# A token tower with expert-choice routing: TensorE's filler matmuls left out of the search of the first half and the steps of its lists

## The diff under test

Calls of `spin` are taken out: the one ahead of the search, those in its rounds (four fillers in each of 12 rounds, three in the last), and those between the steps of the lists, up to the first expert. The fillers ahead of the search (`spin(12, 6)` before the probabilities are turned, and those of the kernel's start) stay. No other instruction is changed. The short branch of the rounds and the order of the rest are as they were.

```diff
-            spin(5, 4)
             for k in range(ROUNDS):
                 total(0, k)
                 if k < ROUNDS - 3:
                     token_rows(k)
-                    spin(4, 4)
                 elif k < ROUNDS - 1:
                     token_rows(2 * k - ROUNDS + 3)
                     token_rows(2 * k - ROUNDS + 4)
-                else:
-                    spin(3, 4)
             thresholds(0)
             total(0, ROUNDS)
             marks(0)
-            spin(2, 4)
             ranks(0)
-            spin(3, 3)
             blocks(0)
-            spin(3, 3)
...
             slots(0)
-            spin(9, 3)
             ranks(1)
-            spin(6, 3)
             blocks(1)
-            spin(3, 3)
             slots(1)
-            spin(3, 3)
             pe.wait_ge(experts_loaded, 5 * 16)
             pe.wait_ge(ones_ready, 1)
             pe.wait_ge(pd_ready, 2)
             pe.wait_ge(blocks_copied, 4)
             gathered(0)
-            spin(2, 3)
             up(0)
```

## The computation

```python
h = _layernorm(h) @ W_router + b_router            # 8192 tokens x 32 experts
Sm = softmax(h)
G_ek, idx_ek = top_k(Sm.T, 256)                    # every expert picks its 256 best tokens
tokens = xf[idx_ek]
up = einsum('gjkh,ghf->gjkf', tok_g, W_up) + b_up  # groups of 4 experts share W_up
Eout = einsum('ekf,efh->ekh', silu(up), W_down) + b_down
y = zeros.at[idx_ek].add(G_ek[..., None] * Eout)   # added to h, the residual
```

## The kernel as it stood

| | |
|---|---|
| median of 3 runs | 430.07 us (426.8 to 433.91) |
| the profiled execution | 425.43 us, span 423.6 us |
| mean granted clock of TensorE | 0.879 |
| busy: PE, DVE, ACT, POOL | 323.5, 266.5, 164.7, 238.0 us |
| chain that ended last | PE 31%, POOL 29%, issue 15%, DVE 12% |
| filler matmuls (L712), as recorded | 91 with one-hots, from 146.6 to 206.0 us; 8 at the start of the kernel |
| a round of the search, from one total (179.69 us) to the next (182.11) | 2.42 us |
| VectorE's three counts in a round (L1658) | 1.41 us on the chain |

### One profiled run, no edit

One profiled execution on the slowest core, in us unless ns is written; L12 is line 12 of the kernel. 1 busy time (PEld: TensorE's weight loads), 2 busy tenths in 40 slices (PEclk: granted clock), 3 DMA queues, 4 the chain that ended last, 5 costly groups with the idle time before them and its releaser, 6 DMA issues.

```text
span 423.6 us, 7336 instructions
## 1 busy us (share of the span) xinstructions
PE 323.5 (76%) x2607; PEld 238.8 (56%) x2617; DVE 266.5 (63%) x918; ACT 164.7 (39%) x321; POOL 238.0 (56%) x223
## 2 busy tenths in 40 slices
PE   7948799999998888788977777886775874866620
PEld 2527368787787645564555555775554753754510
DVE  6999879787878998777898857645433123321010
ACT  4752586555653781232243312243232231331300
POOL 3290185565542200000787877887878787888652
PEclk9985799999999689999999967798789689788865
DMA  5566593000002205740233323232333232333321
GB/s 146 167 209 198 172 331 104 18 0 3 2 2 58 77 11 130 226 149 28 54 42 52 40 46 48 42 52 36 50 42 50 42 44 47 50 42 49 42 24 13
DMA packets 39618, 31.10 MB, mean 73 GB/s; under 512 B 7825, under 2 KB 34871, under 8 KB 39583
## 3 DMA queue, kind: packets, MB, share of 16 engines
q1 hardware_dynamic: 27199, 20.96, 16.5%
q0 software_dynamic: 12384, 9.68, 16.1%
HBM read 18.67 MB, written 11.95 MB: 72 GB/s over the span
## 4 chain that ended last, share of the span: by engine, by line
PE 31%; POOL 29%; issue 15%; DVE 12%; DMA 6%; ACT 3%; SPq 3%; POOLq 0%; DVEq 0%; ACTq 0%
POOL out_dram L696 19%; POOL arC L685 9%; PE ps L801 4%; PE ps L880 4%; PE ps L891 4%; PE ps L881 3%; DMA out_dram<-arC,toki 3%; SPq L570 3%; DMA arC<-rows,rowi 2%; PE ps L936 2%; DVE arB L1658 2%; PE ps L1118 1%; ACT arB L1297 1%; PE ps L820 1%; PE ps L1128 1%
## 5 line engine op out<-in xcount | busy, mean ns | idle before, releaser
L696 POOL DMA_INDIRECT out_dram<-arC,toki x64 | 102.7, 1605 | 28.2 <-issue 17.3
L685 POOL DMA_INDIRECT arC<-rows,rowi x64 | 66.5, 1039 | 30.2 <-issue 18.3
L1118 PE MATMUL ps<-arC,arA 128*128 128x256 f32 (+1 forms) x192 | 65.5, 479 | 15.1 <-ACT arC L1350 15.0
L1784 DVE TENSOR_SCALAR arC<-ps,arC 128x128 f32<-128x128 f32 x64 | 19.5, 345 | 89.1 <-PE ps L1128 83.5
L1128 PEld LDWEIGHTS ps<-arA,arC 128*128 128x128 f32 (+1 forms) x384 | 61.1, 236 | 6.0 <-issue 2.8
L1358 ACT ACTIVATE arC<-ps,bup 128x256 f32<-128x256 f32 (+1 forms) x96 | 43.4, 473 | 49.7 <-PE ps L1118 49.1
L1128 PE MATMUL ps<-arA,arC 128*128 128x128 f32 (+1 forms) x384 | 59.7, 317 | 0.8 <-DVE arC L1784 0.8
L1118 PEld LDWEIGHTS ps<-arC,arA 128*128 128x128 f32 (+1 forms) x192 | 36.3, 208 | 29.3 <-ACT arC L1350 23.1
L1350 ACT ACTIVATE arC<-ps 128x256 f32<-128x256 f32 x32 | 12.3, 384 | 79.7 <-PE ps L1105 79.7
L1658 DVE SCALAR_TENSOR_TENSOR arB<-arB,cand 128x288 bf16<-128x288 f32 x84 | 39.2, 516 | 1.0
L655 POOL TENSOR_TENSOR arB<-arB,rq 128x512 f32<-128x512 f32 x18 | 18.8, 1043 | 33.5 <-issue 21.6
(11 more groups left out here) (285 smaller groups left out, 666.7 us busy)
## 6 DMA issues: line engine op xcount, KB each, us to landing
out_dram<-arC SPq DMA_DIRECT2D x16, 256.0 KB, 2.8
arA<-in_w_up SPq DMA_DIRECT2D x1, 1364.0 KB
arA<-in_w_down SPq DMA_DIRECT2D x1, 1360.0 KB
arA<-factors SPq DMA_DIRECT2D x6, 216.0 KB
rows<-arB SPq DMA_DIRECT2D x1, 1024.0 KB
arC<-rows,rowi POOLq DMA_INDIRECT x64, 2.6
out_dram<-arC,toki POOLq DMA_INDIRECT x64, 3.3
arA<-factors SPq DMA_DIRECT2D x6, 144.0 KB
```

The costliest lines, as they stand in the source:

```text
L685: pool.indirect_dma_start(xg[:, e % 4, h, :], None, table, bass.IndirectOffsetOnAxis(ap=rowi[:, 2 * e + h:2 * e + h + 1], axis=0))\
L696: pool.indirect_dma_start(out, bass.IndirectOffsetOnAxis(ap=toki[:, 2 * n + h:2 * n + h + 1], axis=0), eo[:, n % 4, h, :], None, compute_o ...
L1118: mm(ps[0:n, 1 + k, 0:CAP], wup[:, e // GS, k * P:k * P + n], xgT[:, e % 2, :], start=True, stop=True).then_inc(up_ready, 1)
```

## Expected

The bound was a loop in which VectorE counts, TensorE totals and VectorE derives the next digit. Costs of 5.5 us less 1.2 back gave some 4, taken as 3 since not all coincide: 433 us, range 427.5 to 440.

## Timing with the edit

New time over old: 1.0164, so slower.

With the fillers out the kernel takes 434.18 us (median of 4 runs, 431.51 to 434.73); the kernel before, beside it, 428.44 us. The ratio is 1.0164, with an interval of 1.0122 to 1.0205: some 7 us slower by the ratio and 5.7 by the medians, clear of the noise. The ratio compares the fast runs alone, and one run before (433.91 us, over 1.5% above the fastest) counts in the median only. The profiled execution has a span of 432.9 us and is the slowest of its four; that of before has 423.6. So the pair of traces shows 9.3 us, of which about 7 are the change's.

The account below looks back on a forecast made before the run.

Parts of the forecast that it names:

- The mechanism: Search and lists: without fillers TensorE is busy about 1.3 us of a 2.42 us round, so its clock falls to 1.2 GHz.
- The slowdown of the matmuls: At half clock the same six matmuls take 2.92 us instead of 1.46.
- pass the delay on: Behind the first expert, GpSimd's chain of gathers and scatters sets the end and passes on what it started late; no size.
- the clock would rise again when the slower matmuls fill the engine: In the search, after its fall, the clock was expected to recover as slower matmuls fill TensorE; no size.
- the two rounds with two table blocks: Search: one of these rounds, 2 us at full clock and 4 at half, outlasts VectorE's 2 us, costing 1.5 us.
- it would fall again in the steps of the lists: After recovering in the search, the clock was expected to drop once more in the lists' steps; no size.
- The totals: Search: TensorE's adding up of VectorE's counts takes 0.2 to 0.4 us more in about half of 15 rounds, 2 us.
- Marks, ranks and slots: Steps of the lists after the search: about 1 us more at the lower clock.
- The first expert's up and down: First expert's matmuls: 3 us more at half clock, less some slack, counted as 1 us.
- The 1.2 us to be got back: At most 1.2 us saved: fillers ahead of one search total (0.81 us) and ahead of the first ranks (0.38 us).
- four costs: Totals 2 us, a round with two table blocks 1.5, marks, ranks and slots 1, first expert 1: sum 5.5.

## Review

### Why the prediction was right, and where its terms were not

The prediction said that the fillers buy no time of their own, that without them TensorE's clock falls to 1.2 GHz, and that this costs some 4 us, taken as 3: 433 us in a range of 427.5 to 440. The kernel takes 434.18 us, 1.0164 times the kernel before (1.0122 to 1.0205), some 7 us more. The mechanism was right. The cost was put too low, at 3 us instead of some 7 (5.7 by the medians), and the time still came out within 1.2 us in part by luck: the forecast was counted from 430.07 us, and beside the changed kernel the one before took 428.44.

- The main cause is TensorE's clock, and it is shown. With the fillers out the granted clock is 0.50 from 156 to 192 us and from 196 to 216 us, where it was 1.00; with the same filler instructions left in place, cut from 512 to 32 columns, the clock is 0.50 from 156 to 188 and from 196 to 212 us and the first scatter comes 5.8 us late, as with none (5.85). The Trainium skill, "TensorE: Matmul & The Clock Gate", in "Part 1: The HAM clock gate", says that the throttled state is the default and that activity releases it; these traces agree in that the clock is at 0.50 without the long fillers and at 1.00 with them.
- The slowdown of the matmuls was read rightly: the first expert's six up matmuls took 2.93 us instead of 1.56, and the table matmuls of 128 columns started 107 ns apart (twelve in 1.28 us, from 188.05 to 189.33 us), where they started 56 ns apart before (0.67 us for twelve). By the Trainium skill, "TensorE: Matmul & The Clock Gate", in "Wait — 56ns, not 53.3ns?", such matmuls start 106.7 ns apart when cold and 55.6 when warm; the traces agree.
- The loss has two parts, each shown alone. With only the fillers of the search out the ratio was 1.0075 (1.0045 to 1.0104), with only those of the lists out 1.0062 (1.0025 to 1.0099). At the first scatter they are 2.24 and 3.04 us, together 5.3 of the whole's 5.85. From there GpSimd's gathers and scatters hold about half of the chain of waits (49% before and 47% after, counted from 220 us) and pass the delay on, as predicted.
- That the clock would rise again when the slower matmuls fill the engine did not hold for most of the search. From 156 to 192 us the slow matmuls kept TensorE busy 1.57 us or more in all but one window of 2 us (that one 1.25), and the clock stayed at 0.50. It rose only in the two rounds with two table blocks, where TensorE had no gap. That it would fall again in the steps of the lists held.
- The totals were put at 0.2 to 0.4 us more in half of the 15 rounds, 2 us. A slow total costs 0.21 us of a round (2.63 instead of 2.42) where VectorE does nothing but the search, but the rounds ahead of the ninth total cost nothing: the eighth block of table matmuls waits for a store of table rows, in every kernel, and the 1.18 us that TensorE waited there before took them in. With the fillers out only behind that block the search lost as much after it (1.92 us) as with all of its fillers out (1.90). What was left is 4 rounds, 0.9 us.
- Of the two rounds with two table blocks one was expected to outlast VectorE, by 1.5 us. Together they took 2.0 us more (6.82 instead of 4.85), as both ran mostly at half clock. In the kernel with only the search's fillers out they took 0.95 us more: the clock came back a round sooner, with the same instructions up to there.
- Marks, ranks and slots were put at 1 us; from the thresholds to the first gather it was 0.46 us more (10.55 instead of 10.09), as most of the wait between the steps is VectorE's.
- The first expert's up and down were put at 3 us more, less some slack, so 1 us, and the stage cost 2.5: from the first gather to the first scatter 14.03 us instead of 11.49. This term missed by the most. The slack was not there: before, the scaled rows were ready as GpSimd ended its eighth gather, and it waited 0.30 us; after, 2.95. Nor did the path lead through down. TensorE issues the rank matmuls of the next group of experts between up and down, and VectorE works on those ranks before it scales the first expert's rows. VectorE began on them 2.60 us later than before, counted from the first gather, and scaled the rows 2.1 us after that in both kernels, while down had ended at 210.79 us before and at 217.56 us after, ahead of the scaling both times. Of the 2.60 us the up matmuls are 1.37, the stretch behind them to the last rank matmul 0.89. The timeline of VectorE before and, below, after:

```profile
209.49 0.69 DVE L1732 TENSOR_SCALAR arB<-ps 128x512 bf16<-128x512 f32 x1 [0.39 <-PE ps L1049]
...
211.56 0.60 DVE L1784 TENSOR_SCALAR arC<-ps,arC 128x128 f32<-128x128 f32 x2
```

```profile
216.00 0.69 DVE L1720 TENSOR_SCALAR arB<-ps 128x512 bf16<-128x512 f32 x1 [2.45 <-PE ps L1049]
...
218.06 0.60 DVE L1772 TENSOR_SCALAR arC<-ps,arC 128x128 f32<-128x128 f32 x2
```

- The 1.2 us to be got back, where a filler stood ahead of work that was ready (0.81 us ahead of one total of the search, 0.38 us ahead of the first ranks), came to nothing. The filler ahead of the ninth total is gone, but the table block ahead of it is slower by as much (1.78 us instead of 1.01 and 0.81 of fillers). With the fillers out only behind that block, and so full clock up to there, the 0.8 us did come. The 0.38 us ahead of the ranks were no cost: VectorE's scan, which the ranks need as well, was waiting for ScalarE's copy of the marks to the same moment. The timeline of VectorE before:

```profile
194.14 0.75 DVE L1715 CAST arB<-ps 128x256 bf16<-128x256 f32 x2 [0.18 <-PE ps L1027]
195.13 0.42 DVE L1724 TENSOR_TENSOR_SCAN arB<-cb,arB 128x128 bf16<-128x128 bf16 x1 [0.23 <-ACT arB L1326]
```

So the terms measured 0.9 us (late totals), 2.0 (rounds with two table blocks), 0.5 (marks to slots) and 2.5 (first expert), nothing back, sum 5.9 at the first scatter. The prediction had 2, 1.5, 1 and 1, less 1.2, which is 4.3, and then took 3. That its four costs add up to 5.5, close to the 5.9 measured, is luck, as they were off both ways; taking 1.2 us off and then going down to 3 was wrong.

What stays open: of the 7 us of the ratio about 1 lies behind the first scatter. From it to the end it takes 211.1 us before, 214.0 in the changed kernel's profile, and 210.6 to 212.0 in the four others. The clock comes and goes in the loop of the experts in every kernel. It was 0.50 from 228 to 240 us after the change and 1.00 there before, but over the whole stretch its mean is about the same (0.84 from 224 us on, 0.83 from 218 us on before); no run here tells whether the change has a hand in that 1 us.

### What to carry to other kernels

A filler that costs nothing where it stands can hold up the clock for the stages behind it: price its removal by the matmuls on the path at half clock, those of the next stage and those that stand between its steps included, and not by the fillers' own time. A slower engine costs nothing ahead of a point where all wait for something else (here a store), so find that point first. The slack of the first item of a pipeline is read at the engine that waits for it, and a chain that names a filler names only who came last.

### What the runs showed that was not expected

- The low clock holds at a load as high as that of the high clock: with the fillers of the search out TensorE showed 27.49 us busy of 32 at 0.50, with those of the lists out, in the same stretch, 26.60 us at 1.00. Busy time as the profile shows it did not tell which of the two it would be.
- Without the fillers of the lists the clock fell at 193.5 us, just ahead of the marks (80 matmuls of 32 columns back to back), though the search ahead of it ran at 1.00 with its fillers in, and though the same instructions stood ahead of the marks before, where it stayed at 1.00. From 193.0 to 193.7 us TensorE was all but idle (0.01 us busy). What made the difference is not shown. The marks themselves hardly lost by it: from their first to their last group they took 2.02 us instead of 1.89.
- The moment at which the clock comes back differs between executions of the same instructions by a round, and that alone is 1 us: with all fillers out and with only those of the search out the instructions are the same up to the end of the search, and it came back in the second and in the first of the two rounds with two table blocks.
